# An attention and FP4 feed-forward layer on eight cores: K, V and Q from seven products with shared sums

## The chip, the cores and the metric

The kernel runs on the 8 cores of one Trainium2 chip. The time is that of the device, in microseconds (us), of the slowest core. Each core computes one half (2048 tokens) of one of the four sequences, from its inputs to its rows of the output; the cores exchange nothing. A profile is one execution, and its rows are those of one core.

## The reference

```python
# x: [4, 4096, 2048]; 16 heads of 128; I = 5632
mixed = x @ Wqkv.T                      # q, k, v of every head
attn = softmax(q @ k.T / sqrt(128)); ctx = attn @ v
x = layernorm(x + ctx @ Wproj.T + bproj)
gate, up = split(x @ dequant_fp4(gate_up).T)
y = (silu(gate) * up) @ dequant_fp4(down).T
x = layernorm(x + y / sqrt(mean(y * y) + 1e-6))
```

K and V are needed for all 4096 tokens of a sequence and Q for the core's own 2048; the reference's reshape pairs the sequences in such a way that core pair a computes heads a, a+4, a+8, a+12 of all four sequences w.

## The kernel before, in words

The attention part runs in 8 slots (`SLOTS`). A slot is one sequence w and one pair of heads: `head_column` (L75) reads s as `w, p = divmod(s, 2)`, so the two pairs of a sequence follow each other, and the weights of both pairs lie in `wq`. A slot has 128 steps (`STEPS`). A step on TensorE is (`pe_program`, L544): the scores of step n+2 (`pe_scores`, L368, two matmuls of 512 columns at L376), a piece of the next slot's projections, and the context of step n (`pe_context`, L385, eight matmuls of 129 columns at L395). ScalarE computes the exponential between them (`act_exp`, L602). 16 steps are a block; after each, VectorE divides and evacuates the context bank `pC` (`dve_ctx_evac`: L756, L760, L767), and the first context matmul of the next block waits for that.

The projections (`pe_projections`, L304) go through 8 chunks of 512 tokens. A chunk of x is a bfloat16 tile of 128 x 16 x 512 (16 blocks hc of the contraction), loaded in four quarters by GpSimd (`pool_x`, L1152, x<-xc at L1158) into one of two buffers once the chunk two before it is done; the first K group of a chunk waits for x quarter by quarter. A chunk has the groups K0, K1 (heads 0 and 1, 16 matmuls of 512 columns each at L339), V0, V1 (64 matmuls of 256 columns at L325, x is the stationary side) and, in chunks 0 to 3, Q0, Q1 (like K). A unit is 256 columns, a group has 32, a slot 1280, a step 10 (`STEP_UNITS`). Groups alternate between the PSUM banks 6 and 7 (`pJ`), and each waits until ScalarE has copied the group two before it (`act_proj_evac`, L578).

The first slot's projections stand alone ahead of the first step; the projections of slot s+1 are the fill of slot s's steps, and the last slot has no fill. VectorE also turns the FP4 weights into bfloat16 in the slots (`dve_dequant`, L726): 66 units of 128 x 4096 values, two a block in the first 13 blocks and then one (`dequant_units`), each eight operations at L734 and L738 and two long ones at L743 and L746. SyncE loads the codes and stores the results (`sp_codes`, `sp_weights`). After the slots come the out projection (L417), with 16 transposes a tile at L438, and the FFN, which has its gate and up products in seven products a group already (`pe_product`, L445) and its down products at L517.

## Time and profile before

| what | us |
|---|---|
| three runs | 4003.57, 4501.29, 4809.0 (median 4501.29) |
| the profiled execution | 4004.18 |
| its span on the core shown | 4002.6 |
| spans of its eight cores | 3994.3 to 4002.6 |
| TensorE busy (matmuls) | 3924.6 |
| VectorE busy | 1653.6 |
| ScalarE busy | 1498.2 |

Busy times are of the core whose rows are shown, and the span is from its first instruction to its last; the time of the execution is the slowest core's with what lies around it. Matmuls are pipelined, so the mean duration of one is a latency, and the spacing of matmuls is read from start times. "Idle before" is the time that an engine waited ahead of a group, with what ended the wait. A run of projections stands ahead of 170 us, the eight slots from there to about 2110 us, then the out projection and the FFN.

### The profile page before, as it was taken

Reading aid. Unit: us, or ns where it says so; the run is one execution under the profiler, and the core shown is the slowest. Engines: PE = TensorE matmul, PEld = TensorE weight load, DVE = VectorE, ACT = ScalarE, POOL = GpSimd, SP = SyncE. Lnnn points to the kernel's source line nnn. Section 1 sums busy time; section 2 is a strip of 40 time slices with the busy share of each in tenths; the row PEclk is TensorE's granted clock in tenths of the full one; section 3 lists DMA queues with packets and bytes.
Section 4 is the critical chain, followed back from the end, with each engine's and each line's share of the span. In section 5 each row is a group of like instructions: output and inputs, shape, how many; then the busy total and the mean of one; then the engine's idle time right before and its main releaser. Section 6 shows DMA issues by size and latency. Waiting matters only on the chain.

```text
span 4002.6 us, 68351 instructions; the slowest of 8 cores (3994.3 to 4002.6 us)
## 1 busy us (share of the span) xinstructions
PE 3924.6 (98%) x26041; PEld 2241.8 (56%) x26433; DVE 1653.6 (41%) x2506; ACT 1498.2 (37%) x1802; POOL 213.3 (5%) x403
## 2 busy tenths in 40 slices
PE   7999999999999999999999999999999999999998
PEld 4666667666666666766654444444444444444443
DVE  0045552223222223221026666666312586665036
ACT  1255555555555555555762221122100122121001
POOL 1100000000000000000000000000001000000010
PEclk9999999999999999999999999999999999999999
DMA  9868777565675665767626522222448242223474
GB/s 145 140 153 173 165 176 152 102 128 117 119 133 110 131 120 111 134 129 121 122 55 184 190 106 85 85 95 95 137 153 278 95 147 106 85 85 126 153 237 169
DMA packets 306228, 535.13 MB, mean 134 GB/s; under 512 B 181616, under 2 KB 204144, under 8 KB 279152
## 3 DMA queue, kind: packets, MB, share of 16 engines
q1 hardware_dynamic: 258816, 329.83, 26.4%
q0 software_dynamic: 43488, 179.33, 26.3%
q10 hardware_dynamic: 3600, 21.50, 1.3%
q8 instruction: 223, 3.65, 0.4%
q14 instruction: 101, 0.83, 0.1%
HBM read 564.13 MB, written 115.34 MB: 170 GB/s over the span
## 4 chain that ended last, share of the span: by engine, by line
PE 95%; DMA 2%; ACT 1%; issue 1%; DVE 0%; POOL 0%; DVEq 0%; ACTq 0%; POOLq 0%
PE pJ L339 16%; PE pS L445 13%; PE pC L395 11%; PE pJ L325 11%; PE pS L376 10%; PE pC L445 8%; PE pS L517 8%; PE pJ L445 6%; PE pJ L417 5%; PE pC L517 3%; PE pJ L517 3%; DMA x<-xc 2%; ACT P L602 1%; PE pJ L538 0%; PE pC L538 0%
## 5 line engine op out<-in xcount | busy, mean ns | idle before, releaser
L602 ACT ACTIVATE P<-pS 128x1024 bf16<-128x1024 f32 x1024 | 1023.9, 1026 | 308.5 <-PE pS L376 296.6
L339 PE MATMUL pJ<-x,wq 128*128 128x512 bf16 x2984 | 757.0, 381 | 31.6 <-DMA x<-xc 27.0
L395 PEld LDWEIGHTS pC<-V,P 128*128 128x128 bf16 x8192 | 548.7, 98 | 173.4 <-issue 18.8
L395 PE MATMUL pC<-V,P 128*128 128x129 bf16 x8192 | 633.8, 220 | 7.7 <-DVE ctxg L760 6.7
L756 DVE RECIPROCAL rcp<-pC 128x4 f32<-128x4 f32 x64 | 11.7, 183 | 1441.8 <-PE pC L395 1441.8
L376 PE MATMUL pS<-Q,K 128*128 128x512 bf16 x1826 | 560.9, 379 | 13.8 <-issue 1.7
L339 PEld LDWEIGHTS pJ<-x,wq 128*128 128x128 bf16 x3072 | 300.6, 98 | 385.5 <-issue 37.3
L325 PE MATMUL pJ<-wq,x 128*128 128x256 bf16 x4096 | 514.8, 273 | 0.4
L325 PEld LDWEIGHTS pJ<-wq,x 128*128 128x128 bf16 x4096 | 400.9, 98 | 134.7
L517 PE MATMUL pS<-wd,hffnT 128*128 128x512 bf16 x1382 | 303.5, 379 | 1.4
L662 ACT ACTIVATE slo<-tu 128x512 bf16<-128x512 f32 x88 | 55.4, 630 | 472.4 <-DVE tu L921 472.4
L517 PEld LDWEIGHTS pS<-wd,hffnT 128*128 128x128 bf16 x1408 | 137.8, 98 | 166.1
L1158 POOL DMA_DIRECT2D x<-xc x256 | 136.6, 552 | 1748.8 <-PE pJ L339 1091.7
L417 PE MATMUL pJ<-wp,ctxT 128*128 128x512 bf16 x1000 | 221.4, 379 | 1.9 <-DVE T L835 0.6
L939 DVE BATCH_NORM_STATS2 statY<-y 128x6 f32<-128x512 f32 x60 | 40.6, 691 | 370.4 <-ACT y L669 370.3
L445 PE MATMUL pS<-X,wsum 128*128 128x512 f16 x704 | 163.6, 387 | 5.7 <-DVE wsum L894 3.6
L417 PEld LDWEIGHTS pJ<-wp,ctxT 128*128 128x128 bf16 x1024 | 99.4, 98 | 118.0 <-issue 1.1
L376 PEld LDWEIGHTS pS<-Q,K 128*128 128x128 bf16 x2048 | 155.6, 98 | 8.4 <-issue 2.0
L445 PE MATMUL pC<-X,wsum 128*128 128x512 f16 x704 | 159.1, 379 | 0.0
L445 PE MATMUL pS<-X,wraw 128*128 128x512 f16 x704 | 159.1, 379 | 0.0
L445 PE MATMUL pS<-SX,wraw 128*128 128x512 f16 x704 | 159.1, 379 | 0.0
L445 PE MATMUL pC<-X,wraw 128*128 128x512 f16 x704 | 159.1, 379 | 0.0
(144 smaller groups left out, 3551.9 us busy)
## 6 DMA issues: line engine op xcount, KB each, us to landing
x<-xc POOLq DMA_DIRECT2D x256, 512.0 KB, 12.9
wraw<-wraw_scr SPq DMA_DIRECT2D x88, 1024.0 KB, 4.8
wd<-wdn_scr SPq DMA_DIRECT2D x173, 512.0 KB, 4.0
wraw_scr<-bits SPq DMA_DIRECT2D x44, 1024.0 KB, 5.6
wdn_scr<-bits SPq DMA_DIRECT2D x44, 512.0 KB, 4.7
T<-xrows SPq DMA_DIRECT2D x16, 1024.0 KB, 10.4
h_scr<-T ACTq DMA_DIRECT2D x16, 1024.0 KB, 8.4
res<-h_scr POOLq DMA_DIRECT2D x16, 1024.0 KB, 8.1
```

The lines of the kernel that those rows point to most:

```text
L325: mm = t.matmul(out[:, tt * 256:(tt + 1) * 256], x[:, hc, (2 * h + tt) * 128:(2 * h + tt + 1) * 128], M.wq[:, pair, 1, hc, :], start=(hc = ...
L339: mm = t.matmul(out, M.wq[:, pair, part, hc, h * 128:(h + 1) * 128], x[:, hc, :], start=(hc == 0), stop=(hc == HC - 1))
L376: mm = t.matmul(M.pS[n % 2][:, h * 512:(h + 1) * 512], M.K[s % 2][:, l, kt * 128:(kt + 1) * 128], M.Q[s % 2][:, l, qc * 512:(qc + 1) * 512 ...
L395: mm = t.matmul(M.pC[:, o:o + 129], M.P[n % 3][:, h * 512 + qt * 128:h * 512 + (qt + 1) * 128], M.V[s % 2][:, 2 * p + h, l, :], start=(p = ...
L417: mm = t.matmul(M.bank(6 + q % 2), M.ctxT[tile % CTXT_RING][:, hc, :], M.wp[2 * oc + hc // 8][:, hc % 8, :], start=(hc == 0), stop=(hc == ...
L445: mm = t.matmul(out, w(k // 4, k % 4), x[:, :, k, :], start=start and k == 0, stop=stop and k == HC // 2 - 1, skip_group_check=True)
L517: mm = t.matmul(M.bank((oc % 2) * 4 + tt), M.hffnT[a][:, 4 * ut + j, tt * 128:(tt + 1) * 128], M.wd[du % WD_RING][:, j, :], start=(ut == 0 ...
L602: a.activation(out=M.P[n % 3][:], in_=M.pS[n % 2][:], func=AF.Exp, bias=0.0, scale=NORM).then_inc(S.exp_done, 1)
L662: a.activation(out=M.slo[r][:], in_=M.tu[r][:], func=AF.Silu, bias=0.0, scale=2.0 ** 14).then_inc(S.silu_lo, 1)
L756: v.reciprocal(out=M.rcp[:, c], in_=ctx[:, :, :, 128]).then_inc(S.rcp_done, 1)
L939: bn = v.bn_stats(out=M.statY[tt][:, oc, :], in_=M.y[hf % 2][tt][:, oc * 512:(oc + 1) * 512])
L1158: g.dma_start(out=M.x[gc % 2][:, 4 * q:4 * q + 4, :], in_=M.d_x[w, ch, :, 4 * q:4 * q + 4, :]).then_inc(S.x_in[(gc % 2) * 4 + q], 16)
```

## The change

It has these parts.

- A chunk of 512 tokens is multiplied as a 2 x 2 block product: two heads by two halves of the contraction (hc 0 to 7 and 8 to 15) on the weights' side, two halves of the contraction by two halves of the tokens (256 each) on the side of x. Seven products of half the contraction replace eight, in the order m1, m6, m2, m7, m5, m4, m3 (`ORDER`). m2 adds into m1's bank and the others use sums of operands or of results. A bundle is the seven products of Q, or those of K and V together (`KV`: K in the bank's columns 0 to 255, V in 256 to 511). A K or Q product has 8 matmuls of 256 columns, a V product 16 of 128. The chunk 0 of slot 0 is still computed as before (`pe_plain`).
- The sums of the operands are made by VectorE: three new tiles a weight (`ws`) and one in place, once a head pair; for x three tiles (`xs`) and one in place for each chunk, made during m5, m4 and m3 of the K/V bundle of the chunk before (`dve_x_operands`), after all four quarters of x are in.
- ScalarE copies m1 and m2 of a bundle, VectorE reads the other five (`dve_product`) and adds earlier results to them. TensorE's product g waits for the read of product g-2 (`pe_read`).
- The pair of heads is the outer order of the slots (0 to 3: pair 0, sequences 0 to 3; 4 to 7: pair 1), and one pair's weights are resident. The second pair's are loaded during slots 2 and 3; slot 3's fill holds K and V back until step 16 (`KV_HOLD`).
- A unit is now 128 columns. A slot's fill has 2240 of them, 17.5 a step (`fill_target`).
- Dequantization works on 132 halves of a unit, spread evenly over 55 blocks, in pieces between the reads; no piece is put in a step in which x sums were made, and what is left at the block's last step stands ahead of the context's evacuation.
- All eight loads of the out projection's weights come after the last slot's projections; three were early before.

```diff
+PAIR_SLOTS = 4
+KV_HOLD = (14, 16)
+def slot_bundles(s):
+    return [(s, kind, ch) for ch in range(CHUNKS)
+            for kind in (("Q", "KV") if ch < 4 else ("KV",)) if s or ch]
+BUNDLES = [b for s in range(SLOTS) for b in slot_bundles(s)]
+BUNDLE_AT = {b: j for j, b in enumerate(BUNDLES)}
+ORDER = ("m1", "m6", "m2", "m7", "m5", "m4", "m3")
+FRESH = ("m1", "m6", "m5", "m4")
+PRODUCT_UNITS = {"Q": 16, "KV": 32}
...
+def fill_target(n):
+    s, i = divmod(n, STEPS)
+    total = fill_units(s + 1)
+    if s == 0:
+        return total * (i + 1) // STEPS
+    if s == PAIR_SLOTS - 1:
+        q, (hold, go_on) = 7 * PRODUCT_UNITS["Q"], KV_HOLD
+        if i < go_on:
+            return q * min(i + 1, hold) // hold
+        return q + (total - q) * (i + 1 - go_on) // (STEPS - go_on)
+    return total * (i + 1) // STEPS
+def product_steps(kind):
+    return [2] * 8 + ([1] * 16 if kind == "KV" else [])
...
 def head_column(s, l):
-    w, p = divmod(s, 2)
+    p, w = divmod(s, PAIR_SLOTS)
     return w * 4 + 2 * p + l
...
+    if c >= DEQ_BLOCKS:
+        return range(0)
+    return range(DEQ_UNITS * c // DEQ_BLOCKS, DEQ_UNITS * (c + 1) // DEQ_BLOCKS)
...
+    def w_operand(self, kind, name):
+        w, sums = self.wq["KVQ".index(kind)], self.ws["KVQ".index(kind)]
+        return {"m1": w[:, 0:8, 0:128], "m2": w[:, 8:16, 0:128], "m7": w[:, 0:8, 128:256],
+                "m4": w[:, 8:16, 128:256], "m5": sums[:, 0], "m6": sums[:, 1], "m3": sums[:, 2]}[name]
+    def x_operand(self, gc, name):
+        x = self.x[gc % 2]
+        return {"m1": x[:, 0:8, 0:256], "m2": x[:, 8:16, 0:256], "m7": x[:, 0:8, 256:512],
+                "m3": x[:, 8:16, 256:512], "m5": self.xs[:, 0], "m6": self.xs[:, 1],
+                "m4": self.xs[:, 2]}[name]
...
+def pe_read(t, S, g):
+    if g % 7 in (0, 2):
+        t.wait_ge(S.act_read, act_reads(g))
+    else:
+        t.wait_ge(S.dve_read, dve_reads(g))
+def pe_bundle(t, S, M, b):
+    s, kind, ch = BUNDLES[b]
+    gc = s * CHUNKS + ch
+    first = kind == "Q" or ch >= 4
+    for k, name in enumerate(ORDER):
+        g = 7 * b + k
+        out = M.bank(6 + g % 2)
+        if g < 2:
+            t.wait_ge(S.plain_evac, 5 + g)
+        else:
+            pe_read(t, S, g - 2)
+        if first and name == "m1":
+            t.wait_ge(S.x_in[gc % 2], x_landed(gc))
+        if first and name in ("m6", "m7", "m5", "m4"):
+            t.wait_ge(S.x_sum, x_sums(gc, {"m6": "t2", "m7": "t3", "m5": "t1", "m4": "t4"}[name]))
+        if gc == PAIR_SLOTS * CHUNKS and name == "m1":
+            t.wait_ge(S.w_sum, 4 if kind == "Q" else 6)
+        if b < 2 and name == "m6":
+            t.wait_ge(S.w_sum, 3)
+        x = M.x_operand(gc, name)
+        if kind == "Q" or kind == "KV":
+            w = M.w_operand(kind[0], name)
+            for k8 in range(HC // 2):
+                mm = t.matmul(out[:, 0:256], w[:, k8, :], x[:, k8, :],
+                              start=(name in FRESH and k8 == 0), stop=(k8 == HC // 2 - 1),
+                              skip_group_check=True)
+                if kind == "Q" and k8 == HC // 2 - 1:
+                    mm.then_inc(S.proj_done, 1)
+                yield 2, k8 == HC // 2 - 1 and kind == "Q"
+        if kind == "KV":
+            w = M.w_operand("V", name)
+            for tt in range(2):
+                for k8 in range(HC // 2):
+                    mm = t.matmul(out[:, 256 + tt * 128:256 + (tt + 1) * 128],
+                                  x[:, k8, tt * 128:(tt + 1) * 128], w[:, k8, :],
+                                  start=False, stop=(k8 == HC // 2 - 1), skip_group_check=True)
+                    end = tt == 1 and k8 == HC // 2 - 1
+                    if end:
+                        mm.then_inc(S.proj_done, 1)
+                    yield 1, end
...
+    if ORDER[k] == "m1":
+        a.wait_ge(S.proj_done, g + 1)
+        if b >= 1:
+            a.wait_ge(S.dve_read, 5 * (b - 1) + 2)
+        cols = slice(0, 512 if kind == "KV" else 256)
+        a.copy(out=M.pt[:, cols], in_=bank[:, cols]).then_inc(S.act_read, 1)
+    if ORDER[k] == "m2":
+        a.wait_ge(S.proj_done, g + 1)
+        if s >= 2:
+            a.wait_ge(S.pv_done, (s - 1) * STEPS)
+        for one in kind:
+            cp = a.copy(out=M.block(one, s, ch, 0, 0), in_=M.part(one, bank))
+        cp.then_inc(S.act_read, 1)
...
+def dve_x_operands(v, S, M, gc):
+    x, (t1, t2, t4) = M.x[gc % 2], (M.xs[:, j] for j in range(3))
+    b11, b12, b21, b22 = (x[:, 8 * i:8 * i + 8, 256 * j:256 * j + 256] for i in range(2) for j in range(2))
+    v.wait_ge(S.x_in[gc % 2], x_landed(gc))
+    v.tensor_tensor(out=t1, in0=b12, in1=b11, op=ALU.subtract).then_inc(S.x_sum, 1)
+    v.tensor_tensor(out=b12, in0=b22, in1=b12, op=ALU.subtract).then_inc(S.x_sum, 1)
+    yield
+    v.wait_ge(S.x_sum, x_sums(gc, "t1"))
+    v.tensor_tensor(out=t2, in0=b22, in1=t1, op=ALU.subtract).then_inc(S.x_sum, 1)
+    yield
+    v.wait_ge(S.x_sum, x_sums(gc, "t2"))
+    v.tensor_tensor(out=t4, in0=b21, in1=t2, op=ALU.subtract).then_inc(S.x_sum, 1)
+    yield
...
+    if name == "m6":
+        v.wait_ge(S.act_read, act_reads(7 * b))
+        v.tensor_tensor(out=M.pa[:, cols], in0=bank[:, cols], in1=M.pt[:, cols],
+                        op=ALU.add).then_inc(S.dve_read, 1)
+        return
+    if name == "m7":
+        v.tensor_tensor(out=M.pb[:, cols], in0=bank[:, cols], in1=M.pt[:, cols],
+                        op=ALU.add).then_inc(S.dve_read, 1)
+        return
+    if name == "m5":
+        v.wait_ge(S.dve_read, 5 * b + 2)
+        if s >= 2:
+            v.wait_ge(S.pv_done, (s - 1) * STEPS)
+    head, half, other = {"m5": (1, 1, M.pb), "m4": (1, 0, M.pb), "m3": (0, 1, M.pa)}[name]
+    for one in kind:
+        tt = v.tensor_tensor(out=M.block(one, s, ch, head, half), in0=M.part(one, bank),
+                             in1=M.part(one, other), op=ALU.add)
+    tt.then_inc(S.dve_read, 1)
...
+DEQUANT_NS = 4 * 560 + 2 * 1220
...
+def dve_after_product(v, S, M, g):
+    b, k = divmod(g, 7)
+    s, kind, ch = BUNDLES[b]
+    gc = s * CHUNKS + ch + 1
+    if dve_sums_follow(g):
+        if ORDER[k] == "m5":
+            M.operands = dve_x_operands(v, S, M, gc)
+        next(M.operands)
+    if (s, kind, ch, ORDER[k]) == (PAIR_SLOTS - 1, "KV", CHUNKS - 1, "m6"):
+        for _ in dve_weight_sums(v, S, M, "Q", 1):
+            pass
+    return g + 1
...
+            if i % 16 == 0:
+                units = dve_block_units(v, S, M, n // 16 - 1, exact) if n else iter(())
+                count = len(dequant_units(n // 16 - 1)) if n else 0
+                spent = 0
+            busy = False
+            while g < DONE_AT[n]:
+                dve_product(v, S, M, g)
+                busy = busy or dve_sums_follow(g)
+                g = dve_after_product(v, S, M, g)
+            if s == PAIR_SLOTS - 1 and i in (9, 12):
+                for _ in dve_weight_sums(v, S, M, "K" if i == 9 else "V", 1):
+                    pass
+                busy = True
+            while not busy and i % 16 < 15 and spent < count * DEQUANT_NS * (i % 16 + 1) // 15:
+                took = next(units, None)
+                if took is None:
+                    break
+                spent += took
+            if i % 16 == 15:
+                for _ in units:
+                    pass
+                dve_ctx_evac(v, S, M, n // 16)
...
+    if gc == 2 and q == 0:
+        g.wait_ge(S.plain_done, 6)
+    elif gc > 2 and q == 0:
+        g.wait_ge(S.proj_done, chunk_end(gc - 2))
...
+        if gc == last - 2:
+            g.wait_ge(S.proj_done, bundle_end(PAIR_SLOTS - 1, "Q", 3))
+            g.dma_start(out=M.wq[2][:], in_=M.d_wqkv[1, 2]).then_inc(S.wq_in, 16)
+        if gc == last + 1:
+            g.wait_ge(S.proj_done, chunk_end(last))
+            g.dma_start(out=M.wq[0][:], in_=M.d_wqkv[1, 0]).then_inc(S.wk_in, 16)
+            g.dma_start(out=M.wq[1][:], in_=M.d_wqkv[1, 1]).then_inc(S.wv_in, 16)
```

On TensorE, two steps of the first slot's fill with their neighbours. Before (L376 scores, L339 K, L395 context):

```order
L376 MATMUL pS<-Q_97,K_93 128x512 x2
L339 MATMUL pJ<-x_74,wq 128x512 x5
L395 MATMUL pC<-V_95,P_156 128x129 x8
L376 MATMUL pS<-Q_97,K_93 128x512 x2
L339 MATMUL pJ<-x_74,wq 128x512 x5
L395 MATMUL pC<-V_95,P_157 128x129 x8
```

Now, in a K/V bundle of the same slot (L541 scores, L468 K, L478 V, L560 context; `wq_73` holds K's weights, `wq_74` V's, `xs` the sums of x):

```order
L541 MATMUL pS<-Q_105,K_101 128x512 x2
L468 MATMUL pJ<-x_80,wq_73 128x256
L478 MATMUL pJ<-wq_74,x_80 128x128 x14
L560 MATMUL pC<-V_103,P_164 128x129 x8
L541 MATMUL pS<-Q_105,K_101 128x512 x2
L478 MATMUL pJ<-wq_74,x_80 128x128 x2
L468 MATMUL pJ<-x_80,wq_73 128x256 x8
L560 MATMUL pC<-V_103,P_165 128x129 x8
L541 MATMUL pS<-Q_105,K_101 128x512 x2
L478 MATMUL pJ<-wq_74,x_80 128x128 x16
L468 MATMUL pJ<-xs,ws_76 128x256
```

The scores and the context stand as before; between them the five matmuls of 512 columns have become some 9 to 17 of 256 and 128 columns.

On VectorE, the end of the first block of slot 0. Before, the evacuation of the context is its first work in the slots and the first dequantization follows:

```order
L756 RECIPROCAL rcp<-pC 128x4
L760 TENSOR_TENSOR ctxg<-pC,rcp 128x512
L767 STREAM_TRANSPOSE ctxt_159<-ctxg 128x512
L734 TENSOR_SCALAR bits_146<-pk_142 128x512
L738 TENSOR_SCALAR sgn<-pk_142 128x512
```

Now (L967 and L971 read m6 and m7, L980 m5, m4 and m3; L944, L945 and L948 are sums of x; L1051 to L1062 the context's evacuation):

```order
L967 TENSOR_TENSOR pa<-pJ,pt 128x512
L971 TENSOR_TENSOR pb<-pJ,pt 128x512
L980 TENSOR_TENSOR K_102<-pJ,pb 128x256
L980 TENSOR_TENSOR V_104<-pJ,pb 128x2x128
L944 TENSOR_TENSOR xs<-x_80 128x2048
L945 TENSOR_TENSOR x_80<-x_80 128x8x256
L1051 RECIPROCAL rcp<-pC 128x4
L1055 TENSOR_TENSOR ctxg<-pC,rcp 128x512
L1062 STREAM_TRANSPOSE ctxt_168<-ctxg 128x512
L993 TENSOR_SCALAR bits_155<-pk_151 128x256
L997 TENSOR_SCALAR sgn<-pk_151 128x256
```

The read of m5 and two sums of x now stand ahead of the context's evacuation in step 15.

## Rows read from the trace of the kernel before

**Rows 1.** The page's head and engine line: busy us (share of the span) xinstructions.
```profile
span 4002.6 us, 68351 instructions; the slowest of 8 cores (3994.3 to 4002.6 us)
...
PE 3924.6 (98%) x26041; PEld 2241.8 (56%) x26433; DVE 1653.6 (41%) x2506; ACT 1498.2 (37%) x1802; POOL 213.3 (5%) x403
```
**Rows 2.** The chain that ended last, share of the span by engine and line.
```profile
PE 95%; DMA 2%; ACT 1%; issue 1%; DVE 0%; POOL 0%; DVEq 0%; ACTq 0%; POOLq 0%
PE pJ L339 16%; PE pS L445 13%; PE pC L395 11%; PE pJ L325 11%; PE pS L376 10%; PE pC L445 8%; PE pS L517 8%; PE pJ L445 6%; PE pJ L417 5%; PE pC L517 3%; PE pJ L517 3%; DMA x<-xc 2%; ACT P L602 1%; PE pJ L538 0%; PE pC L538 0%
```
**Rows 3.** Timeline of TensorE in one attention step: start us, us, engine, line, operation.
```profile
603.72 0.60 PE L376 MATMUL pS<-Q,K 128*128 128x512 bf16 x2
604.15 1.24 PE L339 MATMUL pJ<-x,wq 128*128 128x512 bf16 x5
605.23 0.62 PE L395 MATMUL pC<-V,P 128*128 128x129 bf16 x8
...
606.12 1.24 PE L339 MATMUL pJ<-x,wq 128*128 128x512 bf16 x5
```
**Rows 4.** Groups by line and form: busy us, mean ns, idle before and its releasers.
```profile
L602 ACT ACTIVATE P<-pS 128x1024 bf16<-128x1024 f32 x1024 | 1023.9, 1026 | 308.5 <-PE pS L376 296.6 <-remote 6.7 <-issue 0.6
L339 PE MATMUL pJ<-x,wq 128*128 128x512 bf16 x2984 | 757.0, 381 | 31.6 <-DMA x<-xc 27.0
L395 PE MATMUL pC<-V,P 128*128 128x129 bf16 x8192 | 633.8, 220 | 7.7 <-DVE ctxg L760 6.7 <-ACT P L602 0.4
...
L395 PEld LDWEIGHTS pC<-V,P 128*128 128x128 bf16 x8192 | 548.7, 98 | 173.4 <-issue 18.8
L325 PE MATMUL pJ<-wq,x 128*128 128x256 bf16 x4096 | 514.8, 273 | 0.4
```
**Rows 5.** Windows, 252 us of slots: PE, PEld, DVE, ACT, POOL; clock, DMA share.
```profile
670.00:922.00 252.00, 249.95 (x2136) 170.58 (x2173) 70.78 (x104) 147.58 (x169) 16.96 (x32) 1.00 0.62 122
```
**Rows 6.** Timeline of TensorE in the first slot, a chunk's V groups.
```profile
77.00 7.15 PE L325 MATMUL pJ<-wq,x 128*128 128x256 bf16 x64
```
**Rows 7.** Timelines: 16 transposes in a row; one step's context weight loads.
```profile
2157.03 1.06 PE L438 MATMUL pS<-ident,h1b 128*128 128x128 f16 x16
...
173.51 0.65 PEld L395 LDWEIGHTS pC<-V,P 128*128 128x128 bf16 x8
```
**Rows 8.** VectorE's groups by form: busy us, mean ns, idle before.
```profile
L743 DVE TENSOR_TENSOR bits<-bits,sgn 128x2048 int32<-128x2048 int32 x66 | 151.3, 2292 | 7.3 <-DVE sgn L738 0.5
L746 DVE TENSOR_TENSOR bits<-bits,sc 128x4096 bf16<-128x4096 f16 x66 | 151.3, 2292 | 7.2 <-DVE bits L743 0.5
...
L738 DVE TENSOR_SCALAR sgn<-pk 128x512 int32<-128x512 int32 x264 | 110.7, 419 | 0.0
...
L895 DVE TENSOR_TENSOR wraw<-wraw 128x1024 bf16<-128x1024 bf16 x88 | 60.3, 685 | 0.0
...
L760 DVE TENSOR_TENSOR ctxg<-pC,rcp 128x512 bf16<-128x512 f32 x64 | 44.3, 692 | 11.0 <-DVE rcp L756 10.9
...
L756 DVE RECIPROCAL rcp<-pC 128x4 f32<-128x4 f32 x64 | 11.7, 183 | 1441.8 <-PE pC L395 1441.8
```
**Rows 9.** Timeline of TensorE at the end of the first slot's projections.
```profile
144.70 4.48 PE L339 MATMUL pJ<-x,wq 128*128 128x512 bf16 x20 [0.23 <-DMA x<-xc]
...
159.01 4.48 PE L339 MATMUL pJ<-x,wq 128*128 128x512 bf16 x20 [0.25 <-DMA x<-xc]
...
170.53 0.81 PE L376 MATMUL pS<-Q,K 128*128 128x512 bf16 x3
```
**Rows 10.** Timeline of GpSimd: issues of two chunks of x, four quarters each.
```profile
126.29 2.12 POOL L1158 DMA_DIRECT2D x<-xc  x4 [11.77 <-PE pJ L325]
142.42 2.12 POOL L1158 DMA_DIRECT2D x<-xc  x4 [14.01 <-PE pJ L325]
```
**Rows 11.** L1158, landings of one chunk's quarters: latest and earliest of eight chunks.
```profile
DMA to landing us min/median/max: 8.5/15.3/20.8
...
DMA to landing us min/median/max: 6.7/11.5/15.6
```

More of the change, by code:

```diff
@@ new lines, in product_steps, with products_by_step @@
+def product_steps(kind):
+    return [2] * 8 + ([1] * 16 if kind == "KV" else [])
+def products_by_step():
+    done, table = len(slot_bundles(0)) * 7, []
+    for s in range(SLOTS):
+        if s == SLOTS - 1:
+            table += [done] * STEPS
+            continue
+        ends, at = [], 0
+        for _, kind, _ in slot_bundles(s + 1):
+            for _ in range(7):
+                at += sum(product_steps(kind))
+                ends.append(at)
+        steps = [u for _, kind, _ in slot_bundles(s + 1) for _ in range(7) for u in product_steps(kind)]
+        spent = j = k = 0
+        for i in range(STEPS):
+            while spent < fill_target(s * STEPS + i):
+                spent += steps[j]
+                j += 1
+            while k < len(ends) and ends[k] <= spent:
+                k += 1
+            table.append(done + k)
+        done += len(ends)
+    return table
@@ L554, in pe_program @@
         last = s == SLOTS - 1
-        fill = pe_out_proj(t, S, M) if last else pe_projections(t, S, M, s + 1)
+        fill = iter(()) if last else pe_projections(t, S, M, s + 1)
         spent = 0
@@ L560, in pe_program @@
                 pe_scores(t, S, M, n + 2, exact)
-            while spent < STEP_UNITS * (i + 1 - (OC_FIRST if last else 0)):
+            while not last and spent < fill_target(n):
                 spent += next(fill)
             pe_context(t, S, M, n)
+        for _ in fill:
+            pass
+    fill = pe_out_proj(t, S, M)
     for k, _ in enumerate(fill):
@@ L686, in act_program @@
     a.wait_ge(S.consts, 1)
+    act_plain(a, S, M)
     g = 0
[L688 to L689 removed]
+    while g < slot_end(0):
+        act_product(a, S, M, g)
         g += 1
@@ L693, in act_program @@
         last = n % STEPS == STEPS - 1
-        while g < groups_done(n if exact and last else n - 1):
-            act_proj_evac(a, S, M, g)
+        while g < DONE_AT[n if exact and last else max(0, n - 1)]:
+            act_product(a, S, M, g)
             g += 1
```

344 lines of the change are left out of this document (200 added, 144 removed).

## The prediction, made before the changed kernel was run

> **What bounds the kernel now.** I read the head of the page first: TensorE is busy for 3924.6 of 4002.6 us [rows 1]; the windows show its granted clock at 1.00, its level of 2.4 GHz [rows 5]. The chain of waits says the same from the other side: 95% of it is TensorE, 2% is DMA, and the projections' lines L339 and L325 hold 27% of it between them [rows 2]. So a matmul that goes is time that goes, unless something else becomes late. The spare room is elsewhere: over one slot of a later stage, VectorE is busy for 70.8 of 252 us and the DMA engines are at 0.62 [rows 5].
>
> The forecast is for an execution like the profiled one, which took 4004.18 us. The lowest of the three runs shown agrees with it (4003.57), their median (4501.29) does not; I work from the execution whose rows I have. A change below about 2% (80 us) is what a measurement here can hardly tell from none.
>
> **Term 1, the fill of the attention steps.** Read the period of a step from the timeline: the five 512-column products start at 604.15, the eight of the context at 605.23, the next five at 606.12 [rows 3]. So five cost 1.08 us (0.216 each), the step is 1.97 us, the two score products that start at 603.72 take 0.43, and 0.46 is left for eight context products of 129 columns, 0.057 each. The mean durations in the groups (381, 273, 220 ns) are latencies, not spacings [rows 4]. For 256 columns: 64 in 7.15 us [rows 6], so (7.15 - 0.273)/63 = 0.109 each.
>
> Before, a slot's projections are 384 matmuls of 512 columns (K 256, Q 128) and 512 of 256 columns (V): 384 x 0.216 + 512 x 0.109 = 138.8 us. After, K has 7 x 8 x 8 = 448 of 256 columns, Q 7 x 4 x 8 = 224, and V 7 x 8 x 16 = 896 of 128 columns. No projection of before has 128 columns with a weight load of its own for each. The nearest rows are the 16 transposes in a row, 1.06 us [rows 7], so (1.06 - 0.22)/15 = 0.056 each, and the context's 0.057 in runs of eight. The other end: the context's weight loads last 98 ns each [rows 4], and eight of them take 0.65 us [rows 7], so they start (0.65 - 0.098)/7 = 0.079 apart; were V bound by its loads, each matmul would cost 0.079 to 0.098. I take 0.056, as sixteen in a row is just the length of a V run. That gives 672 x 0.109 + 896 x 0.056 = 73.2 + 50.2 = 123.4 us, a saving of 15.4 per slot and 107 us over the seven slots whose fill runs beside attention. The step falls to 0.43 + 0.46 + 0.96 = 1.85 us. ScalarE's exponential (1.03 us a step) stays below it. In slot 3 the fill is only moved (8 units a step in steps 0 to 13, none in 14 and 15, then 19 a step); two steps without fill fall to ScalarE's pace, under 1 us in all.
>
> The Trainium skill, on the page "TensorE: Matmul & The Clock Gate", section "Back-to-back issue gap", speaks against the 0.056: it gives a sustained spacing of about 81 ns for matmuls of 128 columns that each have a weight load, and about 56 ns only for one in isolation. Where the trace has runs of 8 and 16 it disagrees, with 57 and 56 ns; no run here shows such matmuls between ones of 256 columns. By the page an estimate for V is 896 x 0.081 = 73 us a slot, and the sum would be 7 x 23 = 161 us higher.
>
> **Term 2, VectorE.** Slopes first: 2048 int32 take 2292 ns and 512 float32 take 692, so 1.04 ns an element over 0.16 us; in bfloat16 4096 take 2292 and 1024 take 685, so 0.52 ns over 0.15 us [rows 8]. An operand sum of x (2048 bfloat16) is then 1.22 us, a read of 512 columns of PSUM 0.69, one of 256 columns 0.42. Per slot the change adds 32 x sums (39 us), 8 x (2 x 0.69 + 6 x 0.42) = 31 us of reads for K and V, and 4 x 5 x 0.42 = 8 us for Q. Dequantizing in halves costs more: an operation of 256 int32 is about (419 - 150)/2 + 150 = 285 ns, so a half is 8 x 0.285 + 2 x 1.22 = 4.7 us and two are 9.4 where one whole unit took 4 x 0.834 + 2 x 2.29 = 7.9. At 2.4 halves a block it is 90 us a slot. With the context's 14 us VectorE has 182 of 237 us: it fits, but it is no longer idle, and its order is fixed. So where does it arrive late?
>
> - The end of blocks 0 and 6. The m5 of a K/V bundle ends after 272 units (step 15) and 1952 units (step 111), in the middle of the step's fill of 17.5. VectorE then has its read (0.84), the two sums (2.44) and only after them the context's evacuation (the reciprocal's 0.18 and 0.69 [rows 8]), 4.3 us with some 0.1 of hand-overs. TensorE needs that bank after 0.44 (rest of the fill) + 0.46 + 0.43 + 0.96 = 2.3 us. It waits 2.0 us at each.
> - A late x chunk. The load of a chunk is issued when the chunk two before it ends; for chunks without Q, VectorE asks for it at the next chunk's m5, 160/17.5 x 1.85 = 17 us later, and blocks until all four quarters are in. TensorE goes on through m4 and m3 and stops for the next m1, 6.8 us later, while the sums and the m4 read need 3.3: so a chunk may land up to 20.4 us after the issue of its first quarter before TensorE stops. The eight such loads that I looked at landed 15.6 to 20.8 us after their last issue, mean 18.0 [rows 11], plus 1.6 us of issuing: 17.2 to 22.4, mean 19.6. About 1 us a slot, and 1.8 more at step 111, where the context's evacuation stands behind the wait.
> - Dequantizing that catches up after the sums (up to 5 us at a stretch) ahead of the reads of a Q bundle, whose products last only 0.87 us: up to 1.4 us, four places a slot, of which I count half.
>
> Together 4.0 + 2.8 + 2.8, where neighbouring waits share some: I take 8 us a slot. Slot 3 has the steps 15 and 111 elsewhere (4 us) and waits for the second pair's K and V weights (1 MB each, issued at slot 2's end, asked for at steps 9 and 12, some 12 and 16 us later): 2 us. Sum 6 x 8 + 6 = 54 us. Bounds: 7 (all of it covered) and 20 a slot (every load at the late end), 140.
>
> **Term 3, the first slot.** Here there is no attention to cover anything. Its last chunks already run at the pace of the DMA: a K product waits for its last quarter of x at 144.70 and 159.01 [rows 9], 14.3 us apart, and these were issued at 126.29 and 142.42 [rows 10], so a chunk needs 16.6 to 18.4 us from its first issue (I take 17.9), and 14.3 when it queues behind another. Three chunks with Q fall from 64 x 0.216 + 64 x 0.109 = 20.8 to 18.5 us of TensorE, but between chunks the next m1 waits for the m4 read behind two sums and m6 for t2, 2 us: nothing is left. Then let E be the end of chunk 3. x5, issued at E, is in at E+17.9; sums and read take 3.3, so chunk 5 starts at E+21.2 and with 0.4 of waits for t2 ends at E+34. Chunk 4 ended at E+13.4; x6 is in at E+32.2 (behind x5), chunk 6 runs from 35.5 to 48.1. x7, issued at E+34, is in at 51.8, chunk 7 ends at E+67.7. Before, the end is four chunks of 14.0 to 14.3 after E, E+56, at 170.5 with the first score product [rows 9]. That is 11.5 us lost, since TensorE now waits for all of x and for sums behind it, where before it began on a quarter. The attention's first fill waits likewise for x8 behind the code loads (20.8 at the worst in [rows 11]): 3.5 more. I take +15; bounds +4 and +28.
>
> **Sum.** 4004.2 - 107 + 54 + 15 = 3966 us, 1% less. The last slot, out projection and FFN are untouched; the three early loads of the out projection's weights move behind slot 6, under a slot of 130 us that only ScalarE bounds.
>
> **Rivals.**
> - Weight loads set V's pace (slower). For it: each 128-column product needs a load of its own, and the context's loads, 0.079 apart and 0.098 long, both exceed 0.056 [rows 4, 7]. Against: the loads start ahead of their matmuls, and the matmuls of the same rows are 0.057 apart. At 0.079 to 0.098, 0.023 to 0.042 x 896 = 21 to 38 us a slot, over seven slots 144 to 263: 4110 to 4229. It decides from 0.075 on (7 x 896 x 0.019 = 118, then over 2%). Chance 0.08. The figure on "TensorE: Matmul & The Clock Gate" of the Trainium skill would put it at 4127 as an estimate.
> - VectorE is never late (faster). If products wait for nothing and only the DMA stays: 4004.2 - 107 + 7 + 8 = 3912. For it: VectorE has 55 us to spare per slot, and the lateness is 2 us at a time. Against: the fixed order at step 15, which no slack earlier in the block helps. Chance 0.21.
> - Late x everywhere: smaller pieces of codes and stores and more of them at once push loads to 22 to 24 us, each wait blocks VectorE and so both TensorE and the context. 20 us a slot and +25 at the start: 4004.2 - 107 + 140 + 25 = 4062, with a tail over 2%. Chance 0.15, of which 0.04 over 2%.
> - The forecast: 0.56.
>
> Range 3905 to 4062 holds all but the first rival and tails. Faster 0.22, same 0.66, slower 0.12; likeliest case alone 3925 to 4010.
>
> **What would show it.** Right: a step of 1.85 us; V in 0.056 spacing; context products waiting on ctxg for some 2 us at blocks 0 and 6 of slots; the first score product near 182 us where it was at 170.5; VectorE near 180 us busy a slot. Wrong: V spaced by 70 ns or more (first rival), no wait of TensorE on reads or ctxg (second), or waits of 5 us and more of VectorE on x in most chunks (third).

## The result, and the profile after

The changed kernel takes 1.0051 times the time of the kernel before, with a 95% interval of 1.0034 to 1.0068 (of executions that no die-wide slowdown disturbed; the comparisons below are all of that kind). That is within 2%, but it is slower and not faster: 57 us above the forecast. The profiled execution took 4023.4 us, its cores 3996.2 to 4021.9 us. The head and the engine line of its page answer to [rows 1], its chain of waits to [rows 2]:

```profile
span 4021.9 us, 82919 instructions; the slowest of 8 cores (3996.2 to 4021.9 us)
...
PE 3866.0 (96%) x31713; PEld 2477.8 (62%) x31713; DVE 2282.8 (57%) x4101; ACT 1437.4 (36%) x1739; POOL 213.8 (5%) x403
...
PE 84%; DMA 6%; DVE 5%; issue 2%; another core or an unknown queue 1%; SPq 1%; ACT 1%; POOL 0%; DVEq 0%; ACTq 0%; POOLq 0%
```

TensorE's busy time fell by only 59 us, though 107 us of products had gone by the count, and its share of the chain fell from 95% to 84%: DMA has 6% of it now and VectorE 5%. The waits say for what. Columns: engine, the line that waited, who released it, us in total, times, longest:

```profile
PE pC L560 <- DVE ctxg L1055: 56.7, 29, 12.1
DVE bits L993 <- DMA sc<-gsc: 51.9, 12, 11.3
PE pJ L468 <- DVE V L980: 38.8, 26, 9.1
...
DVE ctxt L1062 <- DMA ctxt_scr<-ctxt: 35.5, 2, 25.8
```

The context's wait on its evacuation was 6.7 us in the whole kernel before [rows 4], eight waits of at most 0.9 us, all of them in slot 7.

Where the time stands, on the slowest core of each kernel. A slot is counted from the start of its first context product to that of the next slot's:

| stretch | before (core 6) | after (core 3) | difference | forecast |
|---|---|---|---|---|
| start to the first context product | 173.7 | 194.7 | +21.0 | +15 |
| slots 0 to 6 | 1768.7 | 1755.1 | -13.6 | -107 + 54 = -53 |
| slot 7, without fill | 128.3 | 141.7 | +13.4 | 0 |
| out projection, FFN, end | 1932.0 | 1930.4 | -1.6 | 0 |

So most of the miss is in two rows: 39 us in the slots and 13 us in the last one.

**The products themselves cost what was worked out.** TensorE at the end of the first slot, with one row of VectorE (columns as in [rows 9]):

```profile
160.07 1.04 PE L468 MATMUL pJ<-x,wq 128*128 128x256 bf16 x8
160.95 1.06 PE L478 MATMUL pJ<-wq,x 128*128 128x128 bf16 x16
161.84 1.04 PE L468 MATMUL pJ<-xs,ws 128*128 128x256 bf16 x8
...
173.12 1.22 DVE L944 TENSOR_TENSOR xs<-x 128x2048 bf16<-128x2048 bf16 x1 [8.41 <-DMA x<-xc]
...
176.40 1.86 PE L468 MATMUL pJ<-x,wq 128*128 128x256 bf16 x8 [9.10 <-DVE V L980]
178.06 1.91 PE L478 MATMUL pJ<-wq,x 128*128 128x128 bf16 x16
...
191.43 0.81 PE L541 MATMUL pS<-Q,K 128*128 128x512 bf16 x3
```

Read start to start: eight of 256 columns in 160.95 - 160.07 = 0.88 us, 0.110 each, and sixteen of 128 columns in 0.89, 0.056 each. Then read the two rows behind the wait of 9.10 us: the same sixteen matmuls show 1.91 us instead of 1.06, and the same eight 1.86 instead of 1.04. The windows name it (busy time of PE, PEld, DVE, ACT, POOL; then the granted clock):

```profile
176.40:181.40 5.00, 5.00 (x32) 4.00 (x33) 2.67 (x4) 0.59 (x1) 0.00 (x0) 0.50 1.03 175
182.00:191.00 9.00, 9.00 (x127) 8.55 (x125) 4.15 (x6) 0.65 (x2) 0.00 (x0) 1.00 0.40 78
```

The wait itself is one for x: VectorE waits 8.41 us for the last chunk of the slot, and the read that TensorE needs stands behind its sums. For 5 us after the wait the clock is at 0.50, its level of 1.2 GHz: 32 matmuls in 5 us, where the next 9 us hold 127. TensorE counts as busy all the while, so this loss hides in the busy column.

**The same inside a slot.** Timeline of VectorE and TensorE at the end of block 0 of slot 6:

```profile
1731.08 1.22 DVE L944 TENSOR_TENSOR xs<-x 128x2048 bf16<-128x2048 bf16 x1
...
1732.21 1.22 DVE L945 TENSOR_TENSOR x<-x 128x2048 bf16<-128x2048 bf16 x1
1733.35 0.18 DVE L1051 RECIPROCAL rcp<-pC 128x4 f32<-128x4 f32 x1
1733.70 0.69 DVE L1055 TENSOR_TENSOR ctxg<-pC,rcp 128x512 bf16<-128x512 f32 x1 [0.17 <-DVE rcp L1051]
...
1734.54 0.63 PE L560 MATMUL pC<-V,P 128*128 128x129 bf16 x8 [2.11 <-DVE ctxg L1055]
...
1734.99 1.03 PE L541 MATMUL pS<-Q,K 128*128 128x512 bf16 x2
```

The order is the one predicted: two sums of x, then the reciprocal and the evacuation, and TensorE waits 2.11 us for it (2.0 was worked out). Behind it stands what was not: two score products of 512 columns last 1.03 us, where [rows 3] has 0.60 for the same two. The windows of the next 3.4 us and of a whole late slot:

```profile
1734.60:1738.00 3.40, 3.40 (x25) 2.44 (x25) 2.51 (x8) 1.02 (x1) 0.00 (x0) 0.56 0.31 37
1703.00:1950.00 247.00, 240.56 (x2842) 199.77 (x2840) 160.25 (x337) 140.25 (x159) 14.49 (x28) 0.99 0.56 126
```

Undisturbed, the step is as worked out: sixteen score pairs start between 1800.18 and 1828.08, 1.86 us apart. But slots 0 to 6 of this core hold 12 stretches at half clock, ten of 3.4 us and two of 6.8, 48 us in all. TensorE works for 42 us of them and stands in a wait for the rest; half of the 42 is what the clock costs, 21 us. Before, those slots show none on any core.

**Slot 7.** No projection is left in it, and it still grew by 13.4 us. TensorE's longest wait for a context evacuation stands there (timeline of GpSimd's and SyncE's issues, with the time from the first to the end of the last, and of VectorE and TensorE):

```profile
1949.42 4.24 POOL L1486 DMA_DIRECT2D wp<-wpc  x8
...
1950.53 26.19 SPq L1646 DMA_DIRECT2D ctxt_scr<-ctxt  x4
1976.82 29.00 SPq L1678 DMA_DIRECT2D T<-xrows  x4
2005.91 13.93 SPq L1646 DMA_DIRECT2D ctxt_scr<-ctxt  x8
...
2008.06 0.71 DVE L1062 STREAM_TRANSPOSE ctxt<-ctxg 128x512 bf16<-128x512 bf16 x1 [25.77 <-DMA ctxt_scr<-ctxt]
...
2009.02 0.69 DVE L1055 TENSOR_TENSOR ctxg<-pC,rcp 128x512 bf16<-128x512 f32 x1 [0.17 <-DVE rcp L1051]
2009.85 1.03 PE L560 MATMUL pC<-V,P 128*128 128x129 bf16 x8 [12.06 <-DVE ctxg L1055]
```

At 1949.42 GpSimd issues all eight loads of the out projection's weights (1 MB each) within 4.24 us. SyncE's four small context stores (32 KB each) behind them take 26.19 us to issue, and its four loads of residual rows (1 MB each) 29.00 more, so that its next stores start only at 2005.91. VectorE's transpose waits 25.77 us for the buffer of such a store, the evacuation stands behind the transpose on VectorE, and TensorE waits 12.06 us for the evacuation. The same place in the kernel before shows a milder form of it:

```profile
1942.24 2.66 POOL L1165 DMA_DIRECT2D wp<-wpc  x5
...
1943.15 28.22 SPq L1320 DMA_DIRECT2D ctxt_scr<-ctxt  x4
1971.47 11.14 SPq L1352 DMA_DIRECT2D T<-xrows  x4
1982.70 14.48 SPq L1320 DMA_DIRECT2D ctxt_scr<-ctxt  x8
```

There five loads come at once. The four stores take as long (28.22 us), but the four row loads only 11.14, so the next stores start 40 us behind the first instead of 55. VectorE waited 9.2 us for such a store at the longest, and TensorE never over 0.9 for the evacuation.

### The profile page after: what moved, and what is told of

The parts are those of the page before. It is cut to its first block, busy times and chain, and to the rows that moved or that the text cites. A ratio compares the mean times of both kernels' runs of the same rounds, so it can differ in the third digit from the quotient of the medians.

```text
span 4021.9 us, 82919 instructions; the slowest of 8 cores (3996.2 to 4021.9 us)
## 1 busy us (share of the span) xinstructions
PE 3866.0 (96%) x31713; PEld 2477.8 (62%) x31713; DVE 2282.8 (57%) x4101; ACT 1437.4 (36%) x1739; POOL 213.8 (5%) x403
## 4 chain that ended last, share of the span: by engine, by line
PE 84%; DMA 6%; DVE 5%; issue 2%; another core or an unknown queue 1%; SPq 1%; ACT 1%; POOL 0%; DVEq 0%; ACTq 0%; POOLq 0%
PE pS L611 13%; PE pJ L468 11%; PE pC L560 9%; PE pS L541 9%; PE pS L683 8%; PE pC L611 8%; PE pJ L478 7%; PE pJ L611 6%; PE pJ L583 5%; DMA x<-xc 4%; PE pJ L683 3%; PE pC L683 3%; DMA sc<-gsc 2%; DVE x L945 1%
## 5 line engine op out<-in xcount | busy, mean ns | idle before, releaser
L560 PE MATMUL pC<-V,P 128*128 128x129 bf16 x8192 | 640.4, 222 | 57.3 <-DVE ctxg L1055 56.7
L541 PE MATMUL pS<-Q,K 128*128 128x512 bf16 x2048 | 615.8, 383 | 2.2 <-ACT P L784 2.1
L560 PEld LDWEIGHTS pC<-V,P 128*128 128x128 bf16 x8192 | 538.2, 98 | 110.4 <-issue 67.6
L468 PE MATMUL pJ<-x,wq 128*128 128x256 bf16 x2256 | 323.8, 275 | 32.4 <-DVE V L980 26.8
L468 PEld LDWEIGHTS pJ<-x,wq 128*128 128x128 bf16 x2256 | 214.6, 99 | 105.8 <-issue 38.5
L468 PE MATMUL pJ<-xs,ws 128*128 128x256 bf16 x1504 | 220.4, 276 | 10.6 <-DVE V L980 8.5
L478 PEld LDWEIGHTS pJ<-wq,x 128*128 128x128 bf16 x3024 | 197.6, 98 | 44.8 <-issue 0.4
L478 PE MATMUL pJ<-wq,x 128*128 128x128 bf16 x3024 | 224.6, 220 | 0.3 <-issue 0.3
L993 DVE TENSOR_SCALAR bits<-pk 128x256 int32<-128x256 int32 x528 | 149.9, 284 | 57.1 <-DMA sc<-gsc 51.9
L468 PEld LDWEIGHTS pJ<-xs,ws 128*128 128x128 bf16 x1504 | 143.2, 99 | 60.8 <-issue 16.0
L1004 DVE TENSOR_TENSOR bits<-bits,sgn 128x1024 int32<-128x1024 int32 x132 | 161.3, 1222 | 10.2 <-DVE sgn L997 1.4
L971 DVE TENSOR_TENSOR pb<-pJ,pt 128x256 f32<-128x256 f32 (+1 forms) x94 | 56.2, 598 | 192.1 <-PE pJ L478 153.7
L1008 DVE TENSOR_TENSOR bits<-bits,sc 128x2048 bf16<-128x2048 f16 x132 | 160.9, 1219 | 5.1
```

The costliest lines, as they stand in the source:

```text
L468: mm = t.matmul(out[:, 0:256], w[:, k8, :], x[:, k8, :], start=(name in FRESH and k8 == 0), stop=(k8 == HC // 2 - 1), skip_group_check=True)
L478: mm = t.matmul(out[:, 256 + tt * 128:256 + (tt + 1) * 128], x[:, k8, tt * 128:(tt + 1) * 128], w[:, k8, :], start=False, stop=(k8 == HC / ...
L541: mm = t.matmul(M.pS[n % 2][:, h * 512:(h + 1) * 512], M.K[s % 2][:, l, kt * 128:(kt + 1) * 128], M.Q[s % 2][:, l, qc * 512:(qc + 1) * 512 ...
L560: mm = t.matmul(M.pC[:, o:o + 129], M.P[n % 3][:, h * 512 + qt * 128:h * 512 + (qt + 1) * 128], M.V[s % 2][:, 2 * p + h, l, :], start=(p = ...
L993: v.tensor_scalar(out=bits[:, j * 256:(j + 1) * 256], in0=pk, scalar1=(9, 5, 1, 3)[j], scalar2=0x0E000E00, op0=ALU.logical_shift_left if j ...
L1004: v.tensor_tensor(out=bits[:], in0=bits[:], in1=M.sgn[:], op=ALU.bitwise_or).then_inc(S.deq_part, 1)
```

## The experiments

Two theories stood against each other. **A (order and clock):** VectorE's fixed order makes TensorE wait some 2 us at a time as predicted, and on top each such wait makes the granted clock fall for a while; slot 7 and slot 3 are mishaps of transfers issued at the wrong time. **B (load):** VectorE or the DMA engines are simply too full after the change, or the seven products themselves draw the clock down, so that moving an operation changes nothing. Six runs undo or add one thing each, two put the repairs together.

**ctxfirst: the context's evacuation ahead of the sums of x.** The changed kernel, where in the last step of a block the sums that follow a product run after the context's evacuation; nothing is added or dropped.

```diff
+            later = []
             while g < DONE_AT[n]:
                 dve_product(v, S, M, g)
-                g = dve_after_product(v, S, M, g)
+                if i % 16 == 15:
+                    later.append(g)
+                    g += 1
+                else:
+                    g = dve_after_product(v, S, M, g)
...
                 dve_ctx_evac(v, S, M, n // 16)
+                for one in later:
+                    dve_after_product(v, S, M, one)
```

> The changed kernel with one thing moved: in the last step of a block VectorE evacuates the context bank first and makes the sums of x behind it. Theory (VectorE's fixed order makes TensorE wait, and a wait is followed by a stretch at half clock): the 2.1 us waits of the context at blocks 0 and 6 go in all seven slots (14 x 2.2 = 31 us), with them those half-clock stretches that start there (some 5 to 10 us), so about 3985 us, ratio to the kernel before near 0.995. Rival 1 (the lateness only moves on to the reads of m4 and m3 and to m6 of the next bundle): under 10 us gained, about 4015. Rival 2 (the clock falls from the denser work of the array, not from waits): the same number of half-clock stretches in the slots as in the changed kernel (about 14 on the slowest core).

Measured: 0.9939 [0.9922, 0.9957], median 3977.8 us, cores 3949.8 to 3976.0. On the slowest core slots 0 to 6 take 1714.0 us instead of 1755.1. The end of a block in slot 0:

```profile
220.83 0.69 DVE L1055 TENSOR_TENSOR ctxg<-pC,rcp 128x512 bf16<-128x512 f32 x1
...
221.67 0.61 PE L560 MATMUL pC<-V,P 128*128 128x129 bf16 x8
...
222.26 1.18 DVE L944 TENSOR_TENSOR xs<-x 128x2048 bf16<-128x2048 bf16 x1
```

TensorE's row at 221.67 has no wait. The window of a late slot:

```profile
1690.00:1930.00 240.00, 236.32 (x2804) 193.38 (x2802) 146.91 (x303) 148.43 (x166) 18.34 (x34) 1.00 0.61 133
```

The context's waits of the whole kernel:

```profile
PE pC L560 <- DVE ctxg L1055: 22.9, 13, 12.3
```

The work on VectorE is the same and the DMA share is higher (0.61 against 0.56), yet the half-clock stretches are gone from slots 4 to 6 on all eight cores, and these take 241.2, 241.1 and 240.1 us (248.6, 246.5 and 247.0 before the edit). B can't give that. Of the 22.9 us left, 18.3 are slot 7's. On this core three stretches are left in slots 2 and 3, 17 us. One has a wait of 9.44 us in it; the other two stand behind several shorter waits close together, as here:

```profile
924.21 0.60 PE L468 MATMUL pJ<-x,wq 128*128 128x256 bf16 x4 [1.90 <-DVE V L980]
926.75 0.61 PE L560 MATMUL pC<-V,P 128*128 128x129 bf16 x8 [1.94 <-DVE ctxg L1055]
...
928.31 1.07 PE L560 MATMUL pC<-V,P 128*128 128x129 bf16 x8
```

**stall2: the same wait in the kernel before.** The opposite test, without one of the seven products: in the kernel before, four copies of the context bank run ahead of its evacuation at blocks 0 and 6 of every slot. They add work whose result is not used.

```diff
     ctx = ctx.rearrange("p b (t d) -> p b t d", t=2)
+    if c % QBLOCKS in (0, 6) and c < (SLOTS - 1) * QBLOCKS:
...
+        for k in range(at, at + 4):
+            if k:
+                v.wait_ge(S.pad, k)
+            v.tensor_copy(out=M.hy[:].rearrange("p (b t d) -> p b t d", b=2, t=2),
+                          in_=ctx[:, :, :, 0:128]).then_inc(S.pad, 1)
```

> The kernel before (eight products), with four dummy copies of the context bank by VectorE (0.7 us each, into a tile that nothing reads) ahead of the context's evacuation at blocks 0 and 6 of the seven slots with a fill. It adds the wait alone, without the seven products. Theory (a wait of TensorE of over 2 us is followed by a stretch at half clock): 14 waits of about 2.5 us are 35 us, and most of them are followed by a stretch of 3 us or more at half clock that adds 1.5 us each: the slots grow by 50 to 60 us, the time to about 4055, ratio 1.013. Rival (the half clock comes from the seven products' denser work): no half-clock stretch in the slots, and the slots grow by the waits alone, 35 us or less.

Measured: 1.0147 [1.0125, 1.0169]; slots 0 to 6 take 1824 to 1827 us on all cores, 56 to 59 more than before.

The context's waits, and two of them in TensorE's timeline:

```profile
PE pC L395 <- DVE ctxg L767: 46.9, 22, 3.2
```

```profile
467.56 1.03 PE L395 MATMUL pC<-V,P 128*128 128x129 bf16 x8 [3.19 <-DVE ctxg L767]
...
729.22 0.61 PE L395 MATMUL pC<-V,P 128*128 128x129 bf16 x8 [2.84 <-DVE ctxg L767]
```

The waits grew by 40 us, the slots by 56 to 59. Every slot holds one or two half-clock stretches of 3.4 us, and the slots can be counted by them: with one stretch they take 259.9 to 260.6 us, with two 261.3 to 262.0, so a stretch costs some 1.7 us, half its length. Not each wait of this size brings one: the eight context products after 3.19 us last 1.03, those after 2.84 us last 0.61. Over all eight cores 79 stretches stand behind the 112 waits of 2.7 to 3.2 us. In the changed kernel of the 85 waits of 2.0 to 2.5 us that stand apart from others 48 have one behind them. What decides which was not tested. Since nothing of the new products is in this kernel, the wait alone does it.

**stall8: as much waiting, in smaller pieces.** Two copies at all blocks of slots 0 to 6 in place of four at two.

```diff
-    if c % QBLOCKS in (0, 6) and c < (SLOTS - 1) * QBLOCKS:
+    if c % QBLOCKS in (0, 1, 2, 3, 4, 5, 6, 7) and c < (SLOTS - 1) * QBLOCKS:
...
-        for k in range(at, at + 4):
+        for k in range(at, at + 2):
```

> The kernel before with two such copies at every block of the seven slots (56 places). Waits of about 1.1 us each, 62 us in all. Theory: waits of this length leave the clock up, the slots grow by 60 to 70 us, no half-clock stretch. Rival (any wait lowers the clock, or their sum does): stretches at half clock in most slots, 90 us or more.

Measured: 1.0195 [1.0173, 1.0217]; slots 0 to 6 take 1845.4 us, 78 more than before, each slot 263.6.

The context's waits, one of them in TensorE's timeline, and the window of 260 us:

```profile
PE pC L395 <- DVE ctxg L767: 76.7, 63, 2.3
```

```profile
502.47 0.61 PE L395 MATMUL pC<-V,P 128*128 128x129 bf16 x8 [1.25 <-DVE ctxg L767]
```

```profile
440.00:700.00 260.00, 250.29 (x2150) 168.35 (x2148) 121.05 (x171) 146.89 (x167) 16.96 (x32) 1.00 0.70 153
```

56 waits of 1.25 us on average (1.1 to 1.6) are 70 us, and the slots grew by 78: the wait and some 0.15 us around it, and no half-clock stretch in any of these slots on any core. So the half clock came with single waits of 2 us and more, or with shorter ones close together (ctxfirst, at 924.21 and 926.75), and not with shorter ones that stand apart.

**wppaced: the out projection's weights one by one.** The changed kernel with a wait ahead of each of the eight loads.

```diff
     for j in range(8):
+        g.wait_ge(S.pv_done, (SLOTS - 1) * STEPS + 1 + 13 * j)
         pool_wp(g, S, M, j)
```

> The changed kernel with the eight 1 MB loads of the out projection's weights spread over the last slot, one every 13 steps, where they were issued together at its start. Theory (eight loads at once hold back SyncE's stores of the transposed context, VectorE's transpose waits for a store, the context's evacuation behind it, and TensorE with it for 12 us): the last slot falls from 141.7 to about 129 us, the time from 4023 to about 4010. Rival (SyncE's own four loads of the residual rows hold its stores back): the last slot stays at 138 us or more.

Measured: 1.0003 [0.9993, 1.0014], median 4002.7 us. Slot 7 takes 128.2 or 128.3 us on all eight cores, what it took before the change, where the changed kernel had 137.3 to 141.7.

```profile
PE pC L560 <- DVE ctxg L1055: 44.9, 29, 3.1
```

The wait of 12.1 us is gone with the burst; those of the slots remain. The bytes are the same, and SyncE's own four row loads still stand in their place, so what hurt is eight at once. The ratio gained 19 us, more than slot 7's 9 to 13: the first context product (181.0 to 189.5 us) and slots 0 to 6 (1738.0 to 1748.7 us, 1739.2 to 1758.5 in the changed kernel) came out shorter too, which this edit doesn't explain. So a gain of one edit is uncertain by some us.

**codes4: four buffers for codes and scales in place of two.** VectorE's longest wait in slots 0 to 6 of the changed kernel is in slot 3 (timeline), for scales, with the read of a Q product queued behind it:

```profile
975.47 0.29 DVE L993 TENSOR_SCALAR bits<-pk 128x256 int32<-128x256 int32 x1 [11.27 <-DMA sc<-gsc]
...
976.28 0.42 DVE L980 TENSOR_TENSOR Q<-pJ,pb 128x256 bf16<-128x256 f32 x1
...
976.85 1.01 PE L468 MATMUL pJ<-x,ws 128*128 128x256 bf16 x4 [7.01 <-DVE Q L980]
```

```diff
-    if u >= 2:
-        y.wait_ge(S.deq_done, u - 1)
+    if u >= 4:
+        y.wait_ge(S.deq_done, u - 3)
...
-    if u + 2 < DEQ_UNITS:
-        sp_codes(y, S, M, u + 2)
+    if u + 4 < DEQ_UNITS:
+        sp_codes(y, S, M, u + 4)
```

> The changed kernel with four buffers for the codes and scales of the dequantization instead of two, each load issued two halves earlier. Theory (halving the units halved the time that covers a load, and VectorE's 57 us of waits on scales make product reads late): those waits fall below 10 us, the 7 us wait of TensorE at step 9 of slot 3 goes, and the slots shorten by 10 to 15 us in all, 4010 us. Rival (most of VectorE's waits on codes fall into its spare time): less than 5 us gained outside slot 3, 4016 us or more.

Measured: 1.0004 [0.9994, 1.0014], median 4003.1 us; slot 3 takes 246.1 to 251.9 us (255.7 to 258.0 in the changed kernel). The waits for scales are gone, and TensorE's longest wait for a Q product in slot 3 is 1.1 us. On VectorE the next one in line has come up, for the stores of the dequantized halves:

```profile
DVE bits L995 <- DMA wraw_scr<-bits: 29.4, 9, 5.4
```

So 52 us of waits with two buffers became 29 us on another transfer with four, and the longest fell from 11.3 to 5.4 us.

**plain0: the first slot's products as before.** The first slot computes its K, V and Q by plain products again (all eight chunks, 40 groups as before, each quarter of x waited for by itself; the changed kernel does so with the first chunk alone); the seven products begin with the fill of slot 0.

```diff
-            for kind in (("Q", "KV") if ch < 4 else ("KV",)) if s or ch]
+            for kind in (("Q", "KV") if ch < 4 else ("KV",)) if s]
...
-    for g, kind in enumerate(("K0", "K1", "V0", "V1", "Q0", "Q1")):
...
+    for ch in range(CHUNKS):
+        x = M.x[ch % 2]
+        for k, kind in enumerate(plain_kinds(ch)):
+            g = plain_offset(ch) + k
```

> The changed kernel with all eight chunks of the first slot computed by eight products as before, a chunk of x again taken quarter by quarter; the seven products stay in the seven slots that run beside attention. Theory (in the first slot the sums behind the whole load of x cost more than the saved products give): the first context product comes at 174 to 178 us instead of 194.7, the time is 4003 to 4008. Rival (the first slot is late for another reason, the first fill's wait for chunk 8 and the code loads): it comes after 185 us.

Measured: 1.0030 [1.0014, 1.0046], a gain of 8 us where 15 to 20 were expected, and not clear of noise, as the intervals overlap. The first context product starts at 176.4 to 181.1 us (185.7 to 194.7 in the changed kernel), not at the 174 of before. Timeline of TensorE at its first fill:

```profile
173.17 1.03 PE L485 MATMUL pJ<-x,wq 128*128 128x256 bf16 x8 [2.19 <-DMA x<-xc]
...
179.90 0.37 PE L485 MATMUL pJ<-xs,ws 128*128 128x256 bf16 x1 [5.70 <-DVE wq L953]
```

The load of x for the first fill and the sums of the weights now come due there, where TensorE waits 2.2 us for the one and 5.7 for the other; and slot 0 then takes 248.8 to 253.8 us, where it had 247.5 to 251.2.

**all3 and all4: the repairs together.** all3 has ctxfirst, wppaced and codes4; all4 has plain0 as well.

> The changed kernel with all four edits that were run alone: context first, out projection weights paced, four buffers for the codes, and eight products in the first slot. If they are independent their sum against the changed kernel is -45 - 19 - 19 - 9 = -92 us: 3930 us, ratio 0.981. If context first and the code buffers remove the same waits: 3945.

> As before it, but with the seven products kept in the first slot. If the first slot's loss is its own: 8 to 12 us above the kernel with all four edits. If it came from the waits that the other edits remove: the same time.

Measured: all4 0.9875 [0.9857, 0.9893], lowest 3948.4 us, near the 3945 of the case in which waits are shared and not the 3930 of independent gains; all3 0.9883 [0.9862, 0.9904], lowest 3950.7 us. Both beat the kernel before by 1.2%, and they can't be told apart. Of the 8 us that all4 gains in the first slot (184.2 to 191.0 us in all3, 176.3 to 182.8 in all4) it loses some 4 in slots 0 to 6 (1691.5 to 1702.6 us, 1695.0 to 1706.0). Alone, the four repairs gained 45, 19, 19 and 8 us on the changed kernel by their ratios, 91 together; in one kernel they gain some 70. All four differences are taken from the one ratio of the changed kernel, whose interval is 7 us to either side, so the 91 are uncertain by over 20 us. Whether the repairs shorten some of the same losses is not shown by these numbers; the first slot's part does so. The waits that are left in all4:

```profile
DVE bits L1017 <- DMA wraw_scr<-bits: 29.1, 10, 7.5
...
PE pJ L487 <- DVE V L1004: 15.5, 17, 2.1
...
PE pC L580 <- DVE ctxg L1079: 10.0, 12, 1.6
```

Its slots 5 and 6 take 240.1 and 239.2 us, slot 3 still 250.9.

## Why the prediction was wrong, step by step

**Term 1, the fill (right, 9 us too generous).** 0.110 and 0.056 us a product and a step of 1.86 us stand against 0.109, 0.056 and 1.85. The small difference adds up: slot 6 of all3, without a half clock and with 1 us of waits, takes 239.2 us on all eight cores, and 252.3 before. So the products give 14.1 us a slot where 15.4 were forecast, 98 in seven slots instead of 107. The first rival, V at the pace of its weight loads, is refuted by the row at 160.95: sixteen products of 128 columns, each with its own load and with ones of 256 columns on either side, 0.056 apart. The Trainium skill's sustained 81 ns for 128 columns ("TensorE: Matmul & The Clock Gate", section "Back-to-back issue gap") is not what this trace shows here either: 56 ns holds over 896 such products a slot.

**Term 2, VectorE's lateness (its size too small by 11 us and near in part by luck, its consequence missed).** TensorE's waits on VectorE between 195 and 1950 us sum to some 65 us (context 39.7, V 16.7, Q 7.0, weight sums 1.3) and to nothing before, where 54 was forecast. The waits at the blocks 0 and 6 are the mechanism as worked out: twelve of 2.0 to 2.7 us where 2.0 was forecast. Of the rest less is as forecast. Late x, which was to give 2.8 us a slot, costs VectorE 5.0 us of waits in all seven, 1.3 at the longest; in their place stand waits of the context at the start of slots 1 to 7, which the sum doesn't have (11 us, up to 3.07), and 7.01 us for a Q read in slot 3. VectorE itself did what was worked out: its operations' durations in slot 5 sum to 180 us (182 forecast), with 160 of busy time, as neighbours overlap. **The step that failed is the one from waits to time:** the sum took a wait at its own length. By the traces a wait of 2 us and more often brings 3.4 us at half clock behind it, 1.7 us of loss each time; stall2 shows that the wait alone is enough and stall8 that waits of 1.25 us that stand apart don't do it. In the changed kernel that is 21 us in slots 0 to 6 of the slowest core, and 2.5 in slot 7, where TensorE works for 5 us of a stretch of 13.7. With the wait at the blocks taken out, ctxfirst has no half clock in the late slots.

So the slots' miss of 39 us is 21 for the clock, 11 for waits beyond the forecast and 9 for the products. That is 41; the 2 us between are within the rounding of these estimates.

**Term 3, the first slot (+15 forecast, +21 measured).** The mechanism was right: apart from its very first load TensorE waits there for 40 us where it waited 16 before, 9.10 us of it for one V read behind the sums of the last chunk, whose x landed 18.4 us after its issue (17.9 was taken). The size was off by 6 us. The forecast had no half clock here either, and 27 us of the stretch are at it, 16 of them with TensorE at work; so it cost at most 8 us, and how much of that the pace of the DMA would have taken anyway was not tested apart. plain0 shows that this term is hardly bought back by the old products: 8 us within the noise, and 3 on the mean of the cores once the other repairs are in.

**The last slot (forecast 0, measured +13.4).** A second step failed: the sentence that the early weight loads move under a slot of 130 us that only ScalarE bounds. The slot does have that room, but its VectorE has to store each block's context through SyncE, and behind a burst of eight 1 MB loads its four stores and four row loads take 55 us to issue. The prediction looked at how many bytes move, and not at what is queued behind them. The trace of the kernel before had the sign: behind its five loads the same eight issues took 40 us and VectorE waited 9.2 us for a store, just covered. wppaced gives all of it back.

**Slot 3.** 2 us were allowed for its late weights, by one mechanism. It took 255.7 us where its neighbours took 253.8 and 248.6, and VectorE stood 11.27 us for scales in it and TensorE 7.01 us behind that. The prediction named the code loads only as what delays x. With codes4 that slot is 4 us shorter at the least and 12 at the most, over all cores.

**The rivals.** "VectorE never late" is refuted by the waits. "Late x everywhere" gave the right side of the forecast for the wrong reason: it needs waits of 5 us and more for x at most chunks, and VectorE's sums of x waited for x only ten times in the kernel, 24.8 us in all and 19.8 of them in the first slot; it waited twice as long for scales.

## What to carry to other kernels

Where TensorE is the bound and close to always busy, price a wait of 2 us or more, or several shorter ones close together, at its own length and up to 1.7 us on top (the size seen here), and look for the half clock in the windows, since it counts as busy. When a helper engine gets new work, first put the operation that frees TensorE's bank ahead of it: the same work in another order was worth 45 us here, against the some 98 us of products that the change removes. And look at every transfer that a change lets start earlier or all at once, and ask whose small stores and loads will stand behind it; the trace of the kernel before may show a smaller burst with the same queue behind it.
